# Row centring moved from VectorE to ScalarE in the joining stage, and start-up work of three later stages divided up differently

**Profiler page.** How to read it: one execution, slowest core, us unless ns; L and a number is a source line. 1 busy time by engine, 2 the same in 40 slices (tenths; PEclk the granted TensorE clock), 3 DMA queues, 4 the chain that set the end, 5 groups by cost and what they waited for, 6 DMA issues and landing times. The chain is left out here.

```text
span 3915.8 us, 68396 instructions
## 1 busy us (share of the span) xinstructions
PE 3604.8 (92%) x20846; PEld 2970.9 (76%) x20848; DVE 2434.0 (62%) x4784; ACT 1883.1 (48%) x3420; POOL 2224.8 (57%) x1638
## 2 busy tenths in 40 slices
PE   8699979999999999999684999999979889999998
PEld 8466668888888888888453777777779767777776
DVE  6488844344443444443586777777755567777776
ACT  1478733333333333333345666666633465555554
POOL 2588837666666766665313555555558745554554
PEclk9899989999999999999656999999999989999999
DMA  9133332222222222221471111111146511111111
GB/s 313 50 97 110 100 94 53 51 45 52 55 54 43 54 50 43 64 32 26 124 238 53 56 54 56 60 55 59 40 151 210 160 45 55 54 55 59 56 49 38
DMA packets 299344, 304.92 MB, mean 78 GB/s; under 512 B 108584, under 2 KB 250090, under 8 KB 298980
## 3 DMA queue, kind: packets, MB, share of 16 engines
q1 hardware_dynamic: 177684, 244.16, 20.3%
q0 software_dynamic: 119808, 54.68, 7.6%
q10 hardware_dynamic: 1616, 3.15, 0.3%
HBM read 163.33 MB, written 137.89 MB: 77 GB/s over the span
## 5 line engine op out<-in xcount | busy, mean ns | idle before, releaser
L1203 POOL TENSOR_TENSOR m_ht_lo<-m_act,m_ht_hi 128x492 fp32r<-128x492 f32 x320 | 431.8, 1349 | 319.9 <-DVE m_ht_hi L1143 319.9
L1149 DVE SCALAR_TENSOR_TENSOR m_prod<-m_pH,m_cols,m_gate 128x492 f32<-128x492 f32 x320 | 233.5, 730 | 532.7 <-ACT m_gate L1252 416.2
L1218 POOL DMA_INDIRECT dram_res<-mf_decay_all,m_to_row x160 | 385.6, 2410 | 133.9 <-issue 82.4
L1252 ACT ACTIVATE m_gate<-m_pG,m_gate_bias 128x492 f32<-128x492 f32 x320 | 215.0, 672 | 484.2 <-PE m_pG L1323 480.7
L1342 PE MATMUL m_pO<-m_w_hi,m_ht_hi 128*123 128x256 f32 x1280 | 361.7, 283 | 1.5 <-issue 1.3
L1342 PE MATMUL m_pO<-m_w_lo,m_ht_hi 128*123 128x256 f32 x1280 | 359.4, 281 | 0.0
L1342 PE MATMUL m_pO<-m_w_hi,m_ht_lo 128*123 128x256 f32 x1280 | 359.0, 280 | 0.0
L2026 POOL TENSOR_TENSOR mb_seg_hi<-mb_da_hi,mb_upto 128x1024 fp32r<-128x1024 f32 x64 | 121.0, 1890 | 344.5 <-DVE mb_yz L2155 335.4
L2026 POOL TENSOR_TENSOR mf_seg_hi<-mf_da_hi,mf_upto 128x1024 fp32r<-128x1024 f32 x64 | 121.0, 1890 | 327.3 <-DVE mf_yz L2155 320.6
L1323 PE MATMUL m_pH<-m_xt_hi,m_w_hi 128*128 128x492 f32 x640 | 249.2, 389 | 6.7 <-issue 6.7
L1323 PE MATMUL m_pG<-m_xt_hi,m_w_hi 128*128 128x492 f32 x640 | 248.9, 389 | 0.0
(11 more groups left out here) (485 smaller groups left out, 11037.5 us busy)
## 6 DMA issues: line engine op xcount, KB each, us to landing
m_raw<-in_w_experts SPq DMA_DIRECT2D x32, 768.0 KB, 5.2
dram_buf<-mf_decay_all SPq DMA_DIRECT2D x41, 487.5 KB, 9.4
m_x_in<-dram_buf SPq DMA_DIRECT2D x40, 455.0 KB
dram_xt<-c_xt SPq DMA_DIRECT2D x32, 512.0 KB, 3.1
mf_xt<-dram_xt SPq DMA_DIRECT2D x64, 256.0 KB
mb_xt<-dram_xt SPq DMA_DIRECT2D x64, 256.0 KB, 2.6
dram_buf<-mf_decay_all SPq DMA_DIRECT2D x32, 320.0 KB
n_x_in<-in_x SPq DMA_DIRECT2D x16, 512.0 KB, 8.2
```

Of the source, the lines that this page charges most:

```text
L1149: v.scalar_tensor_tensor(out=prod[hc % 2][:], in0=pH[hc % 2][:], scalar=cols[:, 0, bass.ds(e, 1), hc:hc + 1].rearrange("p o c -> p (o c)") ...
L1203: p.tensor_tensor(ht[1][:, hc, :], act_f[hc % 2][:], ht[0][:, hc, :].bitcast(F32), ALU.subtract).then_inc(h_low.sem, 1)
L1218: pool.indirect_dma_start(res0[:, :], bass.IndirectOffsetOnAxis(ap=to_row[0:GP, it.lane % HELD, t:t + 1], axis=0), scaled_out[it.s][0:GP, ...
L1252: a.activation(gate[hc % 2][:], pG[hc % 2][:], ACT.Identity, bias=gate_bias[u][:, hc:hc + 1]).then_inc(gated.sem, 1)
```

**Timings so far.**

| What | Value |
|---|---|
| time, median of 3 runs | 3922.25 us (3922.17 to 3926.52) |
| profiled execution: its own time, its span | 3917.47 us, 3915.8 us |
| busy: PE, DVE, ACT, POOL, share of the span | 92%, 62%, 48%, 57% |
| joining stage, 1970 to 1990 us: PE, DVE, ACT, POOL busy of 20 us | 18.74, 18.66, 8.80, 3.49 us |
| the same stretch: granted PE clock, DMA share, GB/s | 0.50, 0.78, 255 |
| joining stage: one instruction each on c_xn (L1494), 2 an item | 401 ns |

**Computes.**

```python
xn = _layernorm(x, axis=-1)
x = x + _L0_attn_ref(xn, ...) + _L0_ffn_ref(xn, ...)
xn = _layernorm(x, axis=-1)          # (x - mean) * (var + eps) ** -0.5 : the joining stage
x = x + _L1_attn_ref(xn, ...) + _L1_ffn_ref(xn, ...)

# in _L1_attn_ref (two of these, one on the flipped sequence)
zxbcdt = x @ in_w.T
dt = softplus(zxbcdt[..., -NHEADS:] + dt_bias); xBC = silu(_dconv(xBC, conv_w, conv_b))
y = _ssd(dt, -exp(A_log), xh, Bm, Cm) + Dp[None, None, :, None] * xh
y = y * silu(z); y = y * rsqrt(mean(y * y) + EPS) * norm_w
out = y @ out_w.T
# in _L1_ffn_ref, per expert
y = (silu(buf @ w_gate) * (buf @ w_up)) @ w_down
```

**Change tried.** In the joining stage the centring (x - mean) * rstd leaves VectorE. ScalarE does it as x * rstd + shift, first in its turn, and GpSimd works out shift = 0 - mean * rstd with two more small operations. In both scans: the four copies of `whole` into `whole2` on VectorE are dropped, and ScalarE writes `whole2` straight from PSUM with four exponentials; the diagonal `skip_d` and the scaling of the output weights `ow_n` go from ScalarE to GpSimd; the eight small copies to `skip_c` come before the loop; GpSimd clears only the halo of `u`, and `state` after the first low part of the weights. In the experts stage the first expert's weights are loaded, rounded and split in three parts, and TensorE waits for the part that it needs.

```diff
--- before.py
+++ after.py
@@ -1441,8 +1442,14 @@
                 def root_of(it):
                     pool.wait_ge(norm.sem, norm.at(it.g))
                     p.tensor_tensor(rstd[:, span(it)], var[:, span(it)], env.neg_half[:, 0:G], ALU.pow).then_inc(root.sem, 1)
+                    pool.wait_ge(root.sem, root.at(it.g, 1))
+                    p.tensor_tensor(product[:], mv1[:, span(it), 0], rstd[:, span(it)], ALU.mult).then_inc(root.sem, 1)
+                    pool.wait_ge(root.sem, root.at(it.g, 2))
+                    p.tensor_tensor(shift[:, span(it)], zero[:], product[:], ALU.subtract).then_inc(root.sem, 1)
 
                 p.memset(none[:], 0.0).then_inc(emptied, 1)
+                p.memset(zero[:], 0.0).then_inc(emptied, 1)
+                pool.wait_ge(emptied, 3)
                 root.open(pool)
                 unrolled(DEPTH, ITEMS, (2, root_of))
 
...
@@ -1485,15 +1492,6 @@
                     dve.wait_ge(norm.sem, norm.at(it.g, 2 * G))
                     v.tensor_scalar(var[:, span(it)], mv1[:, span(it), 1], EPS, None, ALU.add).then_inc(norm.sem, 1)
 
-                def centre(it):
-                    dve.wait_ge(root.sem, root.at(it.g))
-                    dve.wait_ge(turned.sem, turned.at(it.g - SL))
-                    if it.again_b:
-                        dve.wait_ge(xn_stored[it.b], it.grp * 16)
-                    for n, t in enumerate(tiles(it)):
-                        i = v.tensor_scalar(xn[it.b][:, n, :], x1[it.b][:, n, :], mv1[:, t, 0:1], rstd[:, t:t + 1], ALU.subtract, ALU.mult)
-                    i.then_inc(centred.sem, 1)
-
                 def low_part(it):
                     dve.wait_ge(high.sem, high.at(it.g))
                     dve.wait_ge(heads.sem, heads.at(it.g - SL))
...
@@ -1512,15 +1510,24 @@
                     for t in tiles(it):
                         v.max_index(which[:, t, :], best[:, t, :], logits1[:, t, :])
 
-                for stage in (summed, norm, centred, low, told_low, bests):
+                for stage in (summed, norm, low, told_low, bests):
                     stage.open(dve)
-                unrolled(DEPTH, ITEMS, (3, centre), (2, add_missed), (4, low_part), (2, measure), (1, tell_low), (7, find_best), (8, find_which))
+                unrolled(DEPTH, ITEMS, (2, add_missed), (4, low_part), (2, measure), (1, tell_low), (7, find_best), (8, find_which))
                 v.tensor_tensor(std1[:], var[:], rstd[:], ALU.mult).then_inc(tail, 1)
                 dve.wait_ge(tail, 1)
                 v.tensor_scalar(std1[:], std1[:], 1.0, None, ALU.add).then_inc(tail, 1)
 
             @block.scalar
             def _(act):
+                def centre(it):
+                    act.wait_ge(root.sem, root.at(it.g))
+                    act.wait_ge(turned.sem, turned.at(it.g - SL))
+                    if it.again_b:
+                        act.wait_ge(xn_stored[it.b], it.grp * 16)
+                    for n, t in enumerate(tiles(it)):
+                        i = nc.scalar.activation(xn[it.b][:, n, :], x1[it.b][:, n, :], ACT.Identity, bias=shift[:, t:t + 1], scale=rstd[:, t:t + 1])
+                    i.then_inc(centred.sem, 1)
+
                 def high_part(it):
                     act.wait_ge(turned.sem, turned.at(it.g))
                     act.wait_ge(heads.sem, heads.at(it.g - SL))
...
@@ -1558,7 +1565,7 @@
                         act.wait_ge(rounded, 4)
                         nc.scalar.activation(last_r[:, 1:BATCH], last_in[:, 1:BATCH], ACT.Copy).then_inc(rounded, 1)
 
-                unrolled(DEPTH, ITEMS, (6, keep), (3, high_part), (4, keep_heads), (0, tell), (0, round_rest))
+                unrolled(DEPTH, ITEMS, (3, centre), (6, keep), (3, high_part), (4, keep_heads), (0, tell), (0, round_rest))
 
             @block.tensor
             def _(pe):
...
@@ -1649,6 +1665,11 @@
                     e = it.g if isinstance(it.g, int) else sp.snap(it.g)
                     sp.wait_ge(w_low.sem, w_low.at(it.g - 4))
                     Carrier.carry(sp)
+                    if first(it):
+
+                        for n in range(3):
+                            sp.dma_start(raw[0][:, n], weights[0, n].rearrange("(k p) f -> p k f", p=P)).then_inc(first_loaded[n], 16)
+                        return
                     sp.dma_start(raw[it.lane][:], weights[bass.ds(e, 1)].rearrange("o w (k p) f -> p (o w) k f", p=P)).then_inc(w_loaded[it.lane], 16)
 
                 def load_rows(it):
...
@@ -1678,7 +1699,14 @@
                 v = nc.vector
 
                 def weights_high(it):
-                    dve.wait_ge(w_loaded[it.lane], it.turn * 16 + 16)
+                    if first(it):
+                        for n in range(3):
+                            dve.wait_ge(first_loaded[n], 16)
+                            v.tensor_copy(w[0][0][:, n], raw[0][:, n]).then_inc(first_high, 1)
+                        dve.wait_ge(first_high, 3)
+                        dve.sem_inc(w_high.sem, 1)
+                        return
+                    dve.wait_ge(w_loaded[it.lane], loaded(it))
                     dve.wait_ge(down.sem, down.at(it.g - 4))
                     v.tensor_copy(w[0][it.lane][:], raw[it.lane][:]).then_inc(w_high.sem, 1)
 
...
@@ -1709,6 +1737,13 @@
                 p = nc.gpsimd
 
                 def split(it):
+                    if first(it):
+                        for n in range(3):
+                            pool.wait_ge(first_high, n + 1)
+                            p.tensor_tensor(w[1][0][:, n], raw[0][:, n], w[0][0][:, n].bitcast(F32), ALU.subtract).then_inc(first_low, 1)
+                        pool.wait_ge(first_low, 3)
+                        pool.sem_inc(w_low.sem, 1)
+                        return
                     pool.wait_ge(w_high.sem, w_high.at(it.g))
                     p.tensor_tensor(w[1][it.lane][:], raw[it.lane][:], w[0][it.lane][:].bitcast(F32), ALU.subtract).then_inc(w_low.sem, 1)
 
...
@@ -1763,11 +1798,14 @@
                         i.then_inc(turned.sem, 1)
 
                 def up_products(it):
-                    pe.wait_ge(w_low.sem, w_low.at(it.g))
+                    if not first(it):
+                        pe.wait_ge(w_low.sem, w_low.at(it.g))
                     pe.wait_ge(x_low.sem, x_low.at(it.g))
                     for f in range(KD):
                         pe.wait_ge(mul.sem, mul.at(it.g - 1, f + 1))
                         for n_w, bank in ((0, pG), (1, pU)):
+                            if first(it) and f == 0:
+                                pe.wait_ge(first_low, n_w + 1)
                             n = 0
                             for k in range(KD):
                                 for i, j in PARTS:
...
@@ -2027,6 +2067,17 @@
                                             upto[:].unsqueeze(1).to_broadcast([P, NH, P]), ALU.mult)
                     i.then_inc(seg_p.sem, 1)
 
+                def skips_made(it):
+                    if first(it):
+                        pool.wait_ge(own_act, 4 + 2 * CC)
+                        p.tensor_tensor(skip_d[:], env.ident[:].unsqueeze(1).to_broadcast([P, CC, P]),
+                                        skip_c[:].unsqueeze(2).to_broadcast([P, CC, P]), ALU.mult).then_inc(skips, 1)
+
+                def scale_out(it):
+                    if first(it):
+                        pool.wait_ge(loads.out_in, 32)
+                        p.tensor_tensor(ow_n[:], ow_raw, norm_c[:].unsqueeze(2).to_broadcast([P, CC, D]), ALU.mult).then_inc(ow_scaled, 1)
+
                 def split_out(it):
                     if first(it):
                         pool.wait_ge(ow_high, 1)
...
@@ -2036,7 +2087,7 @@
                     if it.b % 2 == 0:
                         pair = it.b // 2
                         if first(it):
-                            pool.wait_ge(dt_done, 1 + BATCH)
+                            pool.wait_ge(dt_act, 3)
                             Carrier.carry(pool)
                         pool.wait_ge(renewed.sem, renewed.at(it.q - 2))
                         Carrier.carry(pool)
...
@@ -2088,15 +2139,17 @@
                                 pattern=[[d, P]], channel_multiplier=-d).then_inc(made, 1)
                 p.affine_select(out=past[:], in_=past[:], compare_op=ALU.is_gt, fill=0.0, base=0,
                                 pattern=[[-d, P]], channel_multiplier=d).then_inc(made, 1)
-                p.memset(state[:], 0.0).then_inc(made, 1)
-                p.memset(u[:], 0.0).then_inc(made, 1)
-                pool.wait_ge(made, 7)
+
+                p.memset(u[:, :, :, 0:HALO] if backward else u[:, :, :, P:W], 0.0).then_inc(made, 1)
                 for n, c in enumerate(COLUMNS):
+                    if n == 1:
+                        p.memset(state[:], 0.0).then_inc(made, 1)
                     pool.wait_ge(w_high, n + 1)
                     p.tensor_tensor(w[1][:, :, c], w_raw[:, :, c], w[0][:, :, c].bitcast(F32), ALU.subtract).then_inc(w_low, 1)
+                pool.wait_ge(made, 7)
```

(63 more changed lines are left out.)

**Forecast.** The prediction took a closed ring of TensorE, ScalarE's copies and centring to bound the joining stage at 5.26 us a turn. Its terms summed as 3922 + 37 - 14 = 3945 us, range 3931 to 3956.

**Outcome.** The kernel now needs 0.54% more time.

The changed kernel takes 3941.0 us (median of 7 runs, 3931.87 to 3947.68) against 3922.17 us before (7 runs). The ratio is 1.0054, with a 95% interval of 1.0038 to 1.0071: slower by half a per cent. The profiled execution took 3941.0 us with a span of 3939.3 us.

A forecast was written before the change was run, and what follows sets the result against it.

The forecast's parts named there:

- The ring: Joining stage: TensorE's part, ScalarE's two copies, the centring and TensorE's next turn follow one another; 5.26 us, 1.22 more than now.
- five terms: Joining stage turn: 3.78 us TensorE, 0.04 to ScalarE, 0.56 two copies, 0.83 two activations, 0.05 to TensorE; 5.26 us.
- two activations of 0.42 us: Joining stage: ScalarE's centring as two activations of 128x256, 0.42 us each, 0.83 in the turn.
- TensorE's own part: Joining stage: from TensorE's first turn to the end of its laying, 3.78 us at the low clock.
- 30 turns of +1.22 us, 37 us: Joining stage: about 30 turns have the whole ring, each 1.22 us more than now, +37 us.
- the way to the other side: Joining stage: clock rises to full, TensorE's 3.78 us becomes about 1.9, ring 3.4; 30 turns save 19 us; faster 0.06.
- GpSimd's added operations end a turn early: Joining stage: GpSimd's two operations fall a turn earlier and cost nothing.
- -8 and -3 us: Scans' starts: first saves 8 us (copies about 6.5 net, scaled weights and rounding another 2); second gives back 3.
- -3 us from splitting the first weights in three: Experts stage: TensorE waited for one split of 3.42 us, which now comes in thirds; -3 us.
- +37 in the joining stage and -14 outside: Whole kernel: +37 us from the joining stage, -14 from both scans and the experts; 3922 becomes 3945 us.

**Why the prediction came out close, and which terms were off.**

**The main cause.** The centring was put on ScalarE between two things that wait for each other. At the end of a loop turn TensorE lays a tile, ScalarE copies it (0.56 us), then centres (1.09 us), and TensorE's next turn begins with the rows that were centred. TensorE works through its list in order, so it stands still meanwhile: 1.76 us a turn where it was 0.25. Its own part of the turn became 0.21 us shorter, so a turn of the joining stage went from 4.04 to 5.34 us, and the first scan began 30.4 us later in the trace. The kernel went from 3922.17 to 3941.0 us, a ratio of 1.0054 (1.0038 to 1.0071). The place in the order makes most of it, and not the work: with the centring on the same engine, but one loop turn earlier and ahead of those copies, a turn took 4.20 us on average (4.03 before) and the kernel 3917.41 us (ratio 0.9983), and with GpSimd's two added operations left out of the computation the kernel stayed slow at 3939.74 us (1.0042). Only the joining stage's part is slow: alone it gave 3960.22 us (1.0089, 1.0067 to 1.0112), and the scans' and the experts' parts alone 3907.13 us (0.9959).

**The ring.** The prediction forecast this ring at 5.26 us a turn, from five terms. The mechanism is the one that was measured. The sum is near the measured 5.34, but two terms were off and hid each other, and that part is luck. The centring was sized by two activations of 0.42 us, read from another one of 128x256 whose bias was no tensor and whose rows overlapped: it takes 0.587 us, and two take 1.09 us instead of 0.83. The Trainium skill's page "ScalarE: Activation LUTs", section "What ACT_TABLE_LOAD costs", states about 280 ns + 0.833 ns an element for an activation with a per-partition bias and some 93 ns more for each further such operand, which for 256 elements would be an estimate of 586 ns; the trace agrees with 587. TensorE's own part was taken as 3.78 us; it was 3.57 (1993.45 to 1997.02), as the rows between the projection and the laying closed up. Before, TensorE's making up began 0.10 us after VectorE's low part of the laid rows (1992.58, 1992.68); after, that part was ready 1.8 us ahead (1994.42, 1996.18). That may explain it, but it wasn't tried by itself.

**The number of long turns.** The prediction had 30 turns of +1.22 us, 37 us; the trace showed 30.4. Each long turn cost 1.30, but five of the 27 turns between the start-up and the end were short, 4.1 to 4.3 us. The prediction named the full clock as the way to the other side and took it for all turns or none. It came in some: in the stretch from 1982.2 to 1986.4 us the granted clock was 0.89, TensorE's work 2.41 us instead of 3.58, and that turn took 4.2 us, not the 3.4 that the prediction had for the full clock. A clock above the low level helped here, since TensorE is in the ring. Before, VectorE closed the turn, and a turn with a higher clock gained nothing. The kernel before, a turn at either clock (the columns are the stretch, its length, PE, PEld, DVE, ACT and POOL busy (instructions), granted PE clock, DMA share, GB/s):

```profile
1945.30:1949.30 4.00, 2.71 (x15) 1.67 (x15) 3.76 (x17) 1.82 (x6) 0.70 (x1) 0.86 0.77 256
1949.30:1953.40 4.10, 3.82 (x16) 2.59 (x16) 3.86 (x17) 1.79 (x6) 0.70 (x1) 0.50 0.78 264
```

Both turns took 4.04 us. With only the joining stage's part of the change, two of 27 turns were short, and the joining stage was 3.7 us longer than in the changed kernel; without GpSimd's two operations it was five of 27 again. How many turns are short changes from kernel to kernel or from execution to execution.

**GpSimd costs nothing here.** It was forecast that GpSimd's added operations end a turn early, and leaving them out of the computation changed nothing clear of the noise (3939.74 us against 3941.0). It isn't so in general: once the centring was moved one loop turn earlier, ScalarE waited 27.9 us in 80 for the shift, so GpSimd's operations then stand on the way of the item. What they cost there wasn't tried.

**The scans' starts.** Here the prediction forecast -8 and -3 us. The first scan's start, up to its first masked product, became 8.2 us shorter (49.8 to 41.6), as forecast, but its first four tiles took 47.3 us instead of 44.2 and what follows its last masked product 1.4 us more, so that the stage gained 3.7. The longer first tiles aren't shown to belong to the change: in the kernel without GpSimd's two operations, which has the same scans, they took 45.7 us, and with the scans of before and only the joining part changed 45.8. In the second the start gained 4.4 and the stage 2.9. By time, the parts outside the joining stage were worth more than this pair of traces shows: alone they made the kernel 16 us faster (ratio 0.9959, 0.9945 to 0.9973). The profiled execution of before was 5.8 us faster than the median of 25 of the same kernel, so a gain against it comes out small and a loss large. A part of what varies is seen in the four copies on VectorE that the change removes. They took 7.11 us in the first scan of before and 0.97 in the second, and 7.07 in the second scan of the kernel with the joining part alone, whose scans are those of before. The kernel before, the copies one by one (count, then shortest/median/longest in ns):

```profile
L2206 DVE COPY mf_whole<-mf_whole x4: 219/1071/4655, 2109.4 to 2111.9; 64x128 f32<-64x128 f32 x4
L2206 DVE COPY mb_whole<-mb_whole x4: 211/222/225, 3139.8 to 3140.5; 64x128 f32<-64x128 f32 x4
```

and what GpSimd did beside the first scan's copies:

```profile
2108.87 2.38 POOL L2026 TENSOR_TENSOR mf_seg_lo<-mf_da_lo,mf_upto 128x1024 fp32r<-128x1024 f32 x1
...
2112.67 1.91 POOL L2026 TENSOR_TENSOR mf_seg_hi<-mf_da_hi,mf_upto 128x1024 fp32r<-128x1024 f32 x1
2114.52 1.90 POOL L2026 TENSOR_TENSOR mf_seg_lo<-mf_da_lo,mf_upto 128x1024 fp32r<-128x1024 f32 x1
```

The first copy took 1.92 us, to the end of the first of these products. The longest began at 2111.9 us and took 4.655 us, to the end of the third. The second scan of before, around the copies at 3139.78 to 3140.75 us:

```profile
3137.41 2.45 DVE L2204 TENSOR_TENSOR mb_dt_fade<-mb_dt,mb_fade 128x512 f32<-128x512 f32 x1 [3.60 <-ACT mb_whole L2324]
3137.42 1.89 POOL L2026 TENSOR_TENSOR mb_seg_lo<-mb_da_lo,mb_upto 128x1024 fp32r<-128x1024 f32 x1
...
3141.36 1.89 POOL L2026 TENSOR_TENSOR mb_seg_hi<-mb_da_hi,mb_upto 128x1024 fp32r<-128x1024 f32 x1 [0.17 <-issue]
```

Here the copies fell between two of GpSimd's products, and it was VectorE's product ahead of them that took long, 2.45 us instead of 0.69. So 4.3 us, not 6.1, lie between the two cases. That fits what the Trainium skill says in "SBUF — State Buffer", section "Who interferes with whom": a copy on VectorE in its two-port mode and a GpSimd instruction exclude each other, and the second waits for the whole of the first. By the rows it can be worse than one wait: the longest copy began ahead of two GpSimd products and ended only behind both. Here it is argued from the rows and not tried by itself.

**The experts stage.** The prediction forecast -3 us from splitting the first weights in three; the stage gained 0.3 us. It took GpSimd's 3.42 us as the wait that counts. With it cut, TensorE's first product came 1.65 us earlier, counted from the stage's first transpose (7.6 to 5.95 us), where VectorE's low part of the inputs held it, behind the roundings of the three weight parts. TensorE then stayed at the low clock until 2917.17 us, for 5.2 us instead of the 3.4 before, and the second expert's products began only 0.7 us earlier.

**The balance.** Forecast: +37 in the joining stage and -14 outside, 3945 us. Measured each alone, against the median of 25 runs of the kernel before: +37 and -16; the two together 3941.0 us. In the pair of traces both are smaller, 30.4 and -6.9 us, so that the two misses, of 7 us each, cancel in the sum; as far as the traces go, that is luck too. The +37 of the joining part alone isn't the 37 of the forecast term by term: its joining stage was 34 us longer, with 25 long turns instead of 22, and where the other 3 us by the medians lie stays open. In its trace the scans were 11 us longer too; 4.3 of these are seen in the second scan's start, at the copies, and 4.3 behind the first scan's last masked product, where TensorE's granted clock had fallen to 0.58 over 8 us. Its profiled execution was 5.2 us above its own median, and that of before 5.8 us under its own, so a part of the 11 us may be of the two executions and not of the kernels; a single trace of each doesn't tell.

**What to carry to other kernels.**

Before work moves to an engine with time to spare, follow the new place in its order: what stands just ahead of it, what that waits for, and who waits for the moved result. If one engine stands at both ends, as TensorE here, each of its turns now holds the moved work in full, even where the new engine has time to spare; ScalarE was busy for 8.8 of 20 us here, and the move still cost 1.3 us a turn. The order can be mended, by computing the item one loop turn earlier, and that brought the kernel from 3941.0 to 3917.41 us with the same instructions. But the change without any move of the centring took 3907.13 us: a turn was 4.03 us with the centring on VectorE and 4.20 with it on ScalarE in the better place. Measure the parts of a change apart before one is kept for the sake of the others.

**What the runs showed of the hardware that was not expected.**

- Four copies of 64x128 on VectorE took 0.97 us or 7.07 us in the same place of the same code: GpSimd products of 1.9 us ran beside them where they took 7.07, and none where they took 0.97. A single copy took up to 4.655 us.
- An activation of 128x256 with a scale and a bias per partition took 587 ns, one with the scale alone 506 ns.
- In a loop that repeats the same work, the granted TensorE clock rose for single turns, five of 27 in the changed kernel and two of 27 with its joining part alone, and such a turn took 4.0 to 4.3 us instead of 5.34.
